# The first layer of a routed expert in seven half-batch products, with the second half's activations kept on chip

## The diff under test

For each batch, two chunks of the first layer (a pair, `p`; `g` counts pairs over all batches, 32 in all) are made for both halves of the batch together. The problem is split 2 by 2 in each operand: two chunks of W1 columns, two halves of the contraction (256 rows each), two halves of the tokens. Seven products of 256 rows (Strassen's scheme in Winograd's form) replace eight. GpSimd makes the four sums of weights for every pair. The four sums of activations are made once per batch, by VectorE for the first batch and GpSimd for the others. The seven products are added up in four PSUM banks and three SBUF tiles by ScalarE and VectorE. The order of the products is 0, 1, 2, 3, then two steps of the second layer of the pair before, then 4, 5, 6. The second layer of the first half runs between the pairs; the activations of the second half stay in SBUF (`h1`), and their second layer follows after the pairs.

```diff
-            def hidden(t, u, f):
-                n = NF * t + f
...
-                for ct in range(CT):
-                    cs_ = slice(ct * P, (ct + 1) * P)
-                    for i, (w, l) in enumerate(((w_hi, 0), (w_hi, 1), (w_lo, 0))):
-                        last = pe.matmul(bank[:, H_BANK + f % 2, :], w[:, f % NW, 0, cs_], zT[u][:, l, ct, :],
-                                         start=(ct == 0 and i == 0), stop=(ct == CT - 1 and i == 2))
+            W_OF = ((wa_hi, wa_lo, 0), (wa_hi, wa_lo, 2), (wa_hi, wa_lo, 3), (wa_hi, wa_lo, 1),
+                    (wb_hi, wb_lo, 0), (wb_hi, wb_lo, 1), (wb_hi, wb_lo, 2))
+            def form(g, k):
+                b, p = g // NP, g % NP
+                hi, lo, of = W_OF[k]
+                to = (0, 1, 2, 3, 0, 2, 3)[k]
+                pe.wait_ge(wa_lo_ready if k < 4 else wb_lo_ready, 2 * g + ((1 if k == 0 else 2) if k < 4 else (2 if k == 6 else 1)))
+                if p == 0:
+                    pe.wait_ge(zop_lo_ready, z_pos(b, k))
+                if k < 4:
+                    if p:
+                        if k == 0:
+                            pe.wait_ge(h_hi_ready["11"], g)
+                        elif k == 1:
+                            pe.wait_ge(u2_ready, g)
+                        else:
+                            pe.wait_ge(h_summed["21" if k == 2 else "12"], g)
+                    elif b:
+                        pe.wait_ge(res_ready, TT * (HB * b - 1) + k + 1)
...
+                else:
+                    pe.wait_ge((first_p_taken, u3_ready, h_summed["22"])[k - 4], g + 1)
+                i = 0
+                for c in range(CT // 2):
+                    for w, l in ((hi, 0), (hi, 1), (lo, 0)):
+                        last = pe.matmul(bank[:, PROD_BANK[to], :], w[:, of, c * P:(c + 1) * P], zop[:, k, l, c, :],
+                                         start=(k < 4 and i == 0), stop=(i == 5), skip_group_check=True)
+                        i += 1
+                last.then_inc(prod_done, 1)
...
             def expert(b):
...
+                for p in range(NP):
+                    g = NP * b + p
+                    for k in range(4):
+                        form(g, k)
+                        if g == 1 and k == 1:
                             router(B - 1)
+                    if p:
+                        result(b, 0, 2 * p - 2)
+                        result(b, 0, 2 * p - 1)
+                    form(g, 4)
+                    if g == 0:
+                        for ct in range(CT):
+                            z2_transposes(NT - 1, ct)
+                    form(g, 5)
+                    form(g, 6)
+                result(b, 1, 0)
+                result(b, 1, 1)
+                result(b, 0, NF - 2)
+                result(b, 0, NF - 1)
+                for f in range(2, NF):
+                    result(b, 1, f)
```

GpSimd's sums of weights, and ScalarE's work in the order of one pair:

```diff
+            def weight_sums(g):
...
+                pool.tensor_tensor(s1, w_raw_of(g, 1, 0), w_raw_of(g, 1, 1), ALU.add).then_inc(w_sum_ready, 1)
+                pool.tensor_tensor(s3, w_raw_of(g, 0, 0), w_raw_of(g, 1, 0), ALU.subtract).then_inc(w_sum_ready, 1)
...
+                pool.tensor_tensor(s2, s1, w_raw_of(g, 0, 0), ALU.subtract).then_inc(w_sum_ready, 1)
...
+                pool.tensor_tensor(s4, w_raw_of(g, 0, 1), s2, ALU.subtract).then_inc(w_sum_ready, 1)
...
+            def keep_first(g):
...
+                copy(first_p[:, :], bank[:, PROD_BANK[0], :]).then_inc(first_p_taken, 1)
+            def h_hi_11(g):
+                b, p = g // NP, g % NP
+                act.wait_ge(prod_done, NPROD * g + 5)
...
+                act.activation(h_full[:, :], bank[:, PROD_BANK[0], :], ACT.Relu, bias=b1_of(b, 2 * p))
+                act.activation(h_of("11", 2 * p, 0), bank[:, PROD_BANK[0], :], ACT.Relu, bias=b1_of(b, 2 * p)
+                               ).then_inc(h_hi_ready["11"], 1)
...
+                for p in range(NP):
+                    g = NP * b + p
+                    if p:
+                        h_hi(g - 1, "12")
+                    keep_first(g)
+                    if g == 0:
+                        for ct in range(CT):
+                            take_z2(NT - 1, ct)
+                        store_z2(NT - 1)
+                    if p:
+                        wb_hi_of(g)
...
+                    h_hi(g, "22")
+                    wa_hi_of(g + 1)
+                    w2_hi_of(b, 2 * p)
+                    w2_hi_of(b, 2 * p + 1)
...
+                    h_hi_11(g)
+                    h_hi(g, "21")
```

VectorE's work in the order of one pair, and its sums of activations ahead of the first batch:

```diff
+            def sum_u2(g):
...
+                dve.tensor_tensor(u2[:, :], bank[:, PROD_BANK[1], :], first_p[:, :], ALU.add).then_inc(u2_ready, 1)
+            def sum_u3(g):
...
+                dve.tensor_tensor(u3[:, :], bank[:, PROD_BANK[2], :], u2[:, :], ALU.add).then_inc(u3_ready, 1)
+            def sum_h(g, part):
...
+                dve.scalar_tensor_tensor(h_sum[part][:, :], bank[:, PROD_BANK[of], :], b1_of(b, 2 * p + (part[0] == "2")),
+                                         with_[:, :], ALU.add, ALU.add).then_inc(h_summed[part], 1)
...
+                for p in range(NP):
+                    g = NP * b + p
+                    if p:
+                        h_lo(g - 1, "21")
+                        sum_h(g - 1, "12")
+                        h_lo(g - 1, "12")
...
+                    sum_u2(g)
...
+                    sum_u3(g)
+                    sum_h(g, "22")
+                    h_lo(g, "22")
+                    if p:
+                        wb_lo_of(g)
...
+                    wa_lo_of(g + 1)
+                    w2_lo_of(b, 2 * p)
+                    w2_lo_of(b, 2 * p + 1)
...
+                    h_lo_11(g)
+                    sum_h(g, "21")
...
+                    for i in {(NT - 4, 0): (1,), (NT - 4, 1): (3,), (NT - 3, 2): (2,), (NT - 2, 1): (4,)}.get((t, j), ()):
+                        first_z_sum(i)
+                    for k in {(NT - 3, 0): (0,), (NT - 3, 1): (3,), (NT - 2, 0): (1,), (NT - 2, 2): (2,),
+                              (NT - 1, 0): (4,), (NT - 1, 1): (5,)}.get((t, j), ()):
+                        z_lo_of(0, k)
```

More of the change, by code:

```diff
@@ L237, in half_tile, with z2T_bank, place, z_pos @@
                     bank[:, pT_bank(h3, j, half), :].rearrange("p (k q) -> p k q", q=P))
-        Y_BANK, Z2T_BANK, H_BANK = 7, 4, 6
-        ROUTE_BANK = (7, 7, 7, 4)
+        Y_BANK = 7
+        ROUTE_BANK = (7, 7, 7, 0)
+        PROD_BANK = (6, 7, 4, 5)
+        CHUNKS = 2 * NF
+        def z2T_bank(t, ct):
+            return ct if t == NT - 1 else 4 + ct % 2
+        def place(m):
+            return {NF - 2: NF, NF - 1: NF + 1, NF: NF - 2, NF + 1: NF - 1}.get(m, m)
+        def z_pos(b, k):
+            return NPROD * b + ORDER.index(k) + 1
+        def h1_of(f, l):
+            return h1[f // (NF // 2)][:, f % (NF // 2), l, :]
+        def h_of(part, f, l):
+            return h1_of(f, l) if part[1] == "2" else h0[:, 0 if part == "11" else 1, l, :]
+        def z_raw(b, u):
+            return z_raw0 if u == 0 else z_raw1[1 if b else 0]
+        def w_raw_of(g, row, half):
+            return w1_raw[:, g % 2, row, half * HALF:(half + 1) * HALF]
+        PAIRS = B * NP
         @block.sync
@@ L415, in _ @@
             load_y(NT - 1, B - 1, 1)
-            load_w(first_expert, 0, 2)
-            load_w(first_expert, 0, 3)
             load_b1(first_expert, 0)
             load_x(NT - 1, B - 1, 1)
[L421 to L449, removed]
@@ L451, in _, with expert_loads @@
-            repeat(B, expert_loads)
+            sp.wait_ge(zop_lo_ready, z_pos(0, 5))
+            load_w1(first_expert, 1)
+            sp.wait_ge(zop_lo_ready, NPROD)
+            for m in range(NW2):
+                load_w2(first_expert, 0, m)
+            sp.wait_ge(y_done, TT * NT)
+            load_b2(first_expert, 0)
+            sp.wait_ge(x1_stored[0], 16 * B)
+            sp.wait_ge(x1_stored[1], 16 * B)
+            sp.wait_ge(z2_ready, NT)
+            load_x1(0, 0)
+            def expert_loads(b, e):
+                later = b + 1 < B
+                e2 = None
+                for p in range(NP):
+                    g = NP * b + p
+                    if p == NP - 2 and later:
+                        sp.wait_ge(expert_ready, B)
+                        e2 = expert_of(b + 1)
+                        load_b1(e2, b + 1)
+                    if g + 2 < PAIRS:
+                        load_w1(e if p + 2 < NP else e2, g + 2)
+                    if p == 0 and b:
+                        store_result(b - 1, HB - 1)
+                        load_b2(e, b)
+                    load_w2(e, b, 2 * p + NW2)
+                    load_w2(e, b, 2 * p + NW2 + 1)
+                    if p == 2 and b:
+                        load_x1(b, 0)
+                for m in range(NF, 2 * NF):
+                    if m == NF + 2 and later:
+                        for part in ("11", "12", "21", "22"):
+                            sp.wait_ge(h_lo_ready[part], NP * (b + 1))
+                        load_z(b + 1, 1)
```

(196 more changed lines are left out.)

310 lines of the change are left out of this document (188 added, 122 removed).

## The program it belongs to

```python
x = x + tanh(g_xattn) * attention(layernorm(x), ctx)     # 16 heads, position bias, projection
z = layernorm(x)
scores = z.mean(axis=1) @ Wr + br                         # [B, 8]
top1 = argmax(scores, axis=-1)
h = relu(z @ W1[top1] + b1[top1][:, None, :])             # [B, 1024, 2048]
x = x + tanh(g_ffn) * (h @ W2[top1] + b2[top1][:, None, :])
```

## Where the time went without the edit

| what | value |
|---|---|
| time, median of 3 runs | 2062.3 us (2059.99 to 2064.26) |
| the profiled execution, its own time | 2061.8 us |
| its span in the profile | 2060.0 us |
| TensorE busy | 2040.4 us, 99% of the span |
| VectorE busy | 1489.4 us, 72% |
| ScalarE busy | 1173.2 us, 57% |
| GpSimd busy | 921.9 us, 45% |
| granted TensorE clock, mean | 0.997 of full |
| DRAM traffic | 265.34 MB read, 75.50 MB written |

### One profiled run, no edit

One profiled execution on the slowest core, in us unless ns is written; L12 is line 12 of the kernel. 1 busy time (PEld: TensorE's weight loads), 2 busy tenths in 40 slices (PEclk: granted clock), 3 DMA queues, 4 the chain that ended last, 5 costly groups with the idle time before them and its releaser, 6 DMA issues.

```text
span 2060.0 us, 37054 instructions
## 1 busy us (share of the span) xinstructions
PE 2040.4 (99%) x14148; PEld 1634.5 (79%) x14148; DVE 1489.4 (72%) x2315; ACT 1173.2 (57%) x2085; POOL 921.9 (45%) x894
## 2 busy tenths in 40 slices
PE   9999999999999999999999999999999999999999
PEld 7888877777777777777777777778888888888887
DVE  6444569999999999999999994554655555556554
ACT  3322259999999999999999992422222222222222
POOL 1121237778787878787777885640110101001010
PEclk9999999999999999999999999999999999999999
DMA  8565686655656566555556635963443424335241
GB/s 302 208 238 191 226 236 178 185 162 123 163 157 168 153 185 175 135 154 153 171 153 171 185 93 181 353 223 103 153 138 123 158 98 159 132 123 169 92 140 55
DMA packets 161185, 343.27 MB, mean 167 GB/s; under 512 B 17138, under 2 KB 49906, under 8 KB 158962
## 3 DMA queue, kind: packets, MB, share of 16 engines
q1 hardware_dynamic: 125698, 273.79, 45.3%
q10 hardware_dynamic: 35312, 67.11, 8.9%
HBM read 265.34 MB, written 75.50 MB: 165 GB/s over the span
## 4 chain that ended last, share of the span: by engine, by line
PE 96%; DMA 1%; DVE 1%; SPq 1%; POOL 0%; ACT 0%; issue 0%; DVEq 0%
PE bank L1172 22%; PE bank L1304 17%; PE bank L1319 17%; PE bank L1069 12%; PE bank L1084 12%; PE bank L1190 12%; PE bank L1249 3%; PE bank L1126 1%; DMA y<-y_scr 1%; SPq L364 1%; PE bank L1267 0%; POOL y_hl L499 0%; DMA xin<-x 0%; DVE x L1055 0%; ACT y_hl L544 0%
## 5 line engine op out<-in xcount | busy, mean ns | idle before, releaser
L856 DVE CUSTOM_DVE_ANT_0 xs<-bank,bias_sb 128x1024 f32<-128x1024 f32 x512 | 609.7, 1220 | 30.5 <-PE bank L1084 30.1
L580 ACT ACTIVATE xs<-xs,exp_bias 128x1024 f32<-128x1024 f32 x512 | 582.6, 1145 | 13.8 <-DVE exp_bias L856 13.8
L485 POOL TENSOR_SCALAR xs<-xs,inv_sum 128x1024 f32<-128x1024 f32 x512 | 569.9, 1126 | 25.2
L1172 PEld LDWEIGHTS bank<-ident,xs 128*128 128x128 f32 x4096 | 468.5, 140 | 103.8 <-issue 44.5
L1172 PE MATMUL bank<-ident,xs 128*128 128x128 f32 x4096 | 537.0, 274 | 5.6 <-ACT probsT L544 4.5
L769 ACT ACTIVATE h_full<-bank,b_sb 128x512 f32<-128x512 f32 x128 | 88.1, 688 | 516.0 <-PE bank L1304 516.0
L917 DVE COPY probsT<-bank 128x512 f32<-128x512 f32 x512 | 334.4, 684 | 22.7 <-PE bank L1172 22.7
L1084 PE MATMUL bank<-pack 128*128 128x512 f32 x1024 | 348.5, 431 | 0.1
L544 ACT ACTIVATE probsT<-bank 128x512 f32<-128x512 f32 x512 | 290.0, 595 | 75.3 <-PE bank L1172 66.5
L1304 PE MATMUL bank<-zT_u,w_hi 128*128 128x512 f32 x1024 | 315.8, 390 | 0.7 <-DVE w_lo L965 0.7
L1038 DVE TENSOR_TENSOR h_lo<-h_full,h_hi 128x512 fp32r<-128x512 f32 x128 | 97.9, 765 | 292.7 <-ACT h_hi L772 292.6
(11 more groups left out here) (104 smaller groups left out, 2193.3 us busy)
## 6 DMA issues: line engine op xcount, KB each, us to landing
bias_sb<-bias SPq DMA_DIRECT2D x128, 512.0 KB, 5.8
pack<-q_scr SPq DMA_DIRECT2D x128, 256.0 KB, 6.0
pack<-k_scr SPq DMA_DIRECT2D x128, 256.0 KB, 6.6
w_raw<-W1c SPq DMA_DIRECT2D x128, 256.0 KB, 2.7
w_raw<-W SPq DMA_DIRECT2D x128, 256.0 KB, 2.9
k_scr<-qk_out ACTq DMA_DIRECT2D x32, 512.0 KB, 3.8
q_scr<-qk_out ACTq DMA_DIRECT2D x32, 512.0 KB, 7.5
xin<-x SPq DMA_DIRECT2D x8, 1024.0 KB, 7.1
```

What stands on the lines that cost most here:

```text
L485: pool.tensor_scalar(xs[:, k, :], xs[:, k, :], inv_sum[:, k:k + 1], 0.0, ALU.mult, ALU.add).then_inc(normalised, 1)
L580: act.activation(xs[:, i, :], xs[:, i, :], ACT.Exp, bias=exp_bias[:, i:i + 1], scale=-1.0, accum_out=row_sum[:, i:i + 1]).then_inc(exp_rea ...
L856: dve.tensor_tensor_reduce(out=xs[:, j % NX, :], in0=scores_bank(j), in1=bias_sb[:, qt, :], scale=-INV_SCALE, scalar=3.4e38, op0=ALU.add, ...
L1172: last = pe.transpose(bank[:, pT_bank(h3, j, half), k * P:(k + 1) * P], xs[:, j % NX, kt * P:(kt + 1) * P], ident[:, :])
```

## Measured

Run time went down by 0.79%.

The kernel with the change takes 2046.15 us (median of 4 runs, 2044.21 to 2048.51), against 2063.2 us of the kernel before in the same comparison. The ratio is 0.9921, with a 95% interval of 0.9909 to 0.9933. It is faster by 16 to 17 us, where 43.5 us of matmuls went. The forecast was 2032 us.

What follows compares the result with a forecast made beforehand. TensorE was taken to bound the expert stage. 2062.3 us less 43.5 us of matmuls plus 15 us of stalls and added work gave 2034, taken as 2032 us for overlap; range 2022 to 2056 us.

Steps and rivals of the forecast that it cites:

- What was saved: First layer on TensorE: 42 matmuls instead of 48 per pair, 1.36 us in each of 32 pairs, 43.5 us in all.
- No stall inside an expert: Pairs in the expert stage: work of VectorE, ScalarE and GpSimd fits TensorE's 15.0 us, about 1 us to spare, little stalling.
- The way to a slower kernel: Hand-overs in every pair miss their 1 us and lose 1.5 us each, 48 us, giving about 2080 us; slower 0.09.
- What was given back: Stalls at experts' first pairs, last block's transposes and sums before the stage: 15 us, part of the stalls overlapping.
- Before the stage: Ahead of the expert stage: VectorE's four added sums of 1024 columns, where it is already busy, cost 3 us.
- At the start of the first expert: First pair: 2 us waiting for ScalarE's fifth product, about 4 us for the last block's sixteen transposes and four ScalarE copies.
- At each change of expert: Each expert's first pair: next pair's first product waits 2 us for ScalarE's fifth product, 8 us over four experts.

## Looking back

### Why the prediction was right on the direction and the range, and too low by 14 us

**What was saved: right.** The forecast was 1.36 us in each of 32 pairs, 43.5 us, from 2.72 us per 12 matmuls. A pair takes 14.96 us, the forecast said 15.0 us. Computing one product twice, which puts the 192 saved matmuls back, cost 41.9 us (2088.04 against 2046.15 us).

**No stall inside an expert: right for ordinary pairs.** The forecast was that a pair's hand-overs through ScalarE and VectorE would fit, with about 1 us to spare. How much they had to spare was not measured, but they fit: the chain runs through the pairs without a gap but for 0.2 to 0.3 us in one pair of each expert. In a steady pair VectorE was busy 10.2 to 10.7 us (forecast 10.4 us) and ScalarE 6.6 us (forecast some 9 us). The way to a slower kernel, 1.5 us lost in every pair, did not happen.

**What was given back: the step that failed by size.** The forecast took 15 us for it, and then 2 us off because part of the stalls should overlap. It was about 27 us (43.5 us, less the 16.1 us by which the profiled spans differ), in three places that follow one another on TensorE's path, with no overlap among them.

- *Before the stage*, the forecast had 3 us for VectorE's four added sums of activations; the projection stage ahead ended 7.0 us later. The forecast counted the sums as busy time. It left out VectorE's six splits of 1024 columns there, where the kernel before had four of 512, and it missed what stands in front of the sums: VectorE works in order, and it stood 12.2 us before the first sum since a load of 1 MB, queued among the blocks' own, had not landed. TensorE then waited 2.4 and 6.8 us and the granted clock fell to 0.74. Issuing the two loads 5.8 and 3.4 us earlier gave back 3.9 us on the chain (2042.6 us in all). Making the first batch's sums and splits small besides gave back another 4.5 us (2038.4 us) and left no loss in this stage.
- *At the start of the first expert*, the forecast had 2 us for the fifth product, which ScalarE takes behind weight copies, and 4 us for the last block's transposes; the loss was 9.8 us. TensorE waited 1.1 us for the block, 2.8 us for ScalarE, as foreseen, and 3.4 us for something not foreseen: the last router scores lie in PSUM bank 0, which the second layer writes first, and VectorE took them only behind its sums and splits of the second pair. Of the other 2.5 us, 1.6 us are the low clock in the 24 matmuls behind the last wait. Taking the scores right after the second pair's first sum gave 4.6 us (2041.6 us).
- *At each change of expert*, the forecast had 2 us for the first pair of the next expert, where 1.45 us were lost, and nothing for the second-layer phase before it, where 2.1 us were lost. There VectorE splits the next batch's activations while GpSimd adds biases, and the two took turns: splits of 1.22 us took 2.31 us. With those additions cut from 512 to 8 columns TensorE's waits there (3.2 us in all) vanished and the kernel took 2041.2 us, 5.0 us less.

The third point has a rule behind it. The Trainium skill, "SBUF — State Buffer", section "Who interferes with whom", says that a VectorE instruction with two inputs in SBUF contends with a GpSimd instruction that reads SBUF, and that the one issued second blocks until the first is done. This trace agrees: a split issued 0.9 us into a GpSimd operation of 4.60 us took 4.79 us instead of 1.24 us. The forecast had taken every VectorE duration from a stage in which GpSimd was busy 10 to 15 of 100 us, and took the two engines' work as running side by side. The kernel before already showed VectorE held like this: its 128x4 operation ahead of a block's normalisation, 0.17 us at other times, took 4.20 us from 1336.76 us on, while GpSimd had begun one of 4.51 us at 1336.42 us, and the two ended together. Of the 14.3 us that the forecast read as VectorE's work from 1320 to 1340 us, 3.2 us were this.

**The main cause of the outcome.** The expert stage is bound by TensorE, so an eighth fewer matmuls in the first layer is worth its full 43.5 us; 27 us of it were given back where one kind of work passes into another: 7 us ahead of the stage, about 10 us at its start and 11 us at the three changes of expert. (By the profile these are 28 us; the kernel before lost about 1 us of its own.) With the loads, the scores and the late bias additions changed as above, and a fourth edit besides, the kernel took 2032.6 us, 13.5 us less, with most of the late bias additions left out. The fourth edit had ScalarE take the fifth product ahead of the weight copies in each first pair. It turned waits for ScalarE (5.4 us) into waits for VectorE (5.3 us, and 1.8 us that stayed) and made each of the three later first pairs 0.8 us longer; that this does not show in the time is due to a projection stage that happened to end 2.4 us earlier than with the early loads alone. By the same count some 14 us are still given back in that run's profile: 0.7 us ahead of the stage, about 5 us at the start of the first expert, and 2.8 us at each of the three changes, of which 2.3 us are the first pair's. Which order of work would remove the first pairs' waits was not tried.

### What to carry to other kernels

When a change removes work from a bound engine, price the steady loop by its matmuls, and then walk through each transition (the stage ahead, the first and last pass, the change of batch) with the order of every engine's program, since an operation put into an in-order queue can cost what it waits for and not only what it takes (here 12.2 us in front of a sum of 1.23 us). Where VectorE and GpSimd both work on SBUF operands, take durations from a stretch where both are as busy as they will be. Moving one operation forward in a chain through several engines brought nothing here, since the next one in the chain was already as late.

### What the runs showed of the hardware

Equal VectorE operations took two to four times as long beside GpSimd (1.22 against 2.31 to 4.79 us for 1024 columns), and GpSimd's likewise (0.74 against 1.72 us for 256 columns, 3.02 against 4.97 us for four normalisations), each held, by the start and end times, for the rest of the other's instruction. And a short wait of TensorE cost more than itself. After 3.4 us of waiting for the router scores, with 2.8 us of waiting some microseconds before it, the next 24 matmuls took 7.08 us instead of 5.44 us, the granted clock being partly at 1.2 instead of 2.4 GHz (0.91 of full over 20 us). Where the 3.4 us were taken away and the 2.8 us stayed, they took 5.44 us at full clock.
